# Weight splits, rotation additions and normalisations placed anew in an eight-core adaLN transformer block

### Which function is being tuned?

```python
mod = (silu(c) @ wmod).reshape(2, 6, 1, 512)          # sa, ca, ga, sb, cb, gb; |ga|, |gb| >= 0.25
h = layernorm(x) * (1 + ca) + sa
q, k = rope(h @ wq), rope(h @ wk)                     # 32 and 8 heads of 128
v = h @ wv
attn = softmax(where(j <= i and j > i - 128, q k^T / sqrt(128), lowest))
x = x + ga * ((attn @ v) @ wo)
h = layernorm(x) * (1 + cb) + sb
x1, x2 = split(h @ w12.T + b12)
x = x + gb * ((silu(x1) * x2) @ w3.T + b3)
```

### Which lines change?

The second weight piece of a slot is split ahead of the rotation's addition. In the opening the subtraction of `dT` stands before splits 4 and 5, and ScalarE swaps key head 1 before it copies `dT`. Merge and maximum of slot 1 are done within slot 0, and the third piece of slot 1 is split before merge and maximum of slot 2. The gate arithmetic of slot 11 stands before its late splits, ScalarE normalises slot 12 in GpSimd's place, modulation blocks 10 to 15 are dealt anew to slots 9 to 15, and the last product (`last_down`) finishes one half of its columns before it begins the other.

```diff
@@ -92,13 +92,13 @@
 MOD_KINDS = [1, 0, 2, 5, 3, 4]
 CA, SA, GA, GB, SB, CB = (KT * i for i in range(6))
 
-MOD_USED = {2: [0], 3: [1, 2], 4: [3], 5: [4, 5], 6: [6], 8: [7, 8], 9: [9], 10: [10, 11], 11: [12, 13], 14: [14, 15]}
+MOD_USED = {2: [0], 3: [1, 2], 4: [3], 5: [4, 5], 6: [6], 8: [7, 8], 9: [9, 10], 10: [11, 12], 14: [13, 14], 15: [15]}
 MOD_SLOT = {b: u for u, blocks in MOD_USED.items() for b in blocks}
 MOD_BUFS = 4
 
 MOD_LOADS = {u: [b for b in MOD_SLOT if u == (MOD_SLOT[b - MOD_BUFS] + 1 if b >= MOD_BUFS else 0)] for u in range(UNITS)}
 
-ACT_NORMS = [*range(1, 11), UNITS - 3, UNITS - 2]
+ACT_NORMS = [*range(1, 11), *range(UNITS - 4, UNITS - 1)]
 
 NORM_FIRST = (1, 2, 7, 8)
 
@@ -616,12 +616,19 @@
                         last = nc.tensor.transpose(o[:, j * P:(j + 1) * P], ff[:, t, 1, m * P:(m + 1) * P], ident[:])
                     last.then_inc(f_tr, 1)
 
-            def down(t):
+            def last_down():
 
                 pe.wait_ge(f_silu, 1)
                 pe.wait_ge(f_x4, 1)
-                for i in range(len(x4_banks[t])):
-                    down_part(t, i, len(x4_banks[t]))
+                width = D // 2
+                for j, o in enumerate(down_banks[1]):
+                    for m in range(KT):
+                        if j == 0 and m % 2 == 0:
+                            pe.wait_ge(f_lo, parts_before[1] + m // 2 + 1)
+                        piece, at = ("w3", m // 2), (m % 2) * 512 + j * width
+                        last = mm3(o[:, 0:width], x4T[:, 0, m, P:2 * P], x4T[:, 1, m, P:2 * P],
+                                   part_of(piece, 0, at, width), part_of(piece, 1, at, width), m == 0, m == KT - 1)
+                    last.then_inc(f_down, 1)
 
             def down_part(t, i, n):
 
@@ -665,7 +672,7 @@
             down_part(0, 0, 2)
             x4_trans(1)
             down_part(0, 1, 2)
-            down(1)
+            last_down()
 
         @block.scalar
         def _(act):
@@ -770,9 +777,9 @@
             split(2)
             split(3)
             swap(("K", 0))
+            swap(("K", 1))
             act.wait_ge(d_sub, 2)
             nc.scalar.copy(dT[:, 0], d32[:]).then_inc(d_hi, 1)
-            swap(("K", 1))
             split(4)
             split(5)
             swap(("Q", 0, 0))
@@ -1044,14 +1051,14 @@
             cosines(("K", 0))
             cosines(("K", 1))
             rope_add(("K", 0))
-            split(4)
-            rope_add(("K", 1))
-            split(5)
             dve.wait_ge(d_hi, 1)
             nc.vector.tensor_tensor(dT[:, 1], d32[:], dT[:, 0], ALU.subtract).then_inc(d_done, 1)
+            rope_add(("K", 1))
+            split(4)
+            split(5)
             cosines(("Q", 0, 0))
+            cosines(("Q", 0, 1))
             split(6)
-            cosines(("Q", 0, 1))
             rope_add(("Q", 0, 0))
             rope_add(("Q", 0, 1))
             value_lo(("V", 1, 0))
@@ -1087,7 +1094,7 @@
             for u in range(UNITS):
                 if 3 <= u <= LATE:
                     result_lo(u - 2)
-                if u != 2:
+                if u not in (1, 2):
                     merge(u)
                     row_max(u)
                 if u > LATE:
@@ -1097,10 +1104,11 @@
                 if u == 0:
                     rope_add(to_add.pop(0))
                 if u in SOONER:
-                    for b in MOD_USED.get(u, ())[:1]:
+                    ahead = UNITS - 1 - u
+                    for b in MOD_USED[u][:ahead]:
                         late_block(b)
                     recip(u)
-                    for b in MOD_USED.get(u, ())[1:]:
+                    for b in MOD_USED[u][ahead:]:
                         late_block(b)
                 split(SPLITS[u][0])
                 jobs = list(SLOT_JOBS[u])
@@ -1111,12 +1119,19 @@
                 if u not in (*EXPS_FIRST, *SOONER):
                     recip(u)
 
+                if u == 11:
+                    gates()
                 if u not in SOONER:
                     for b in MOD_USED.get(u, ()):
                         late_block(b)
+                behind = list(SPLITS[u][1:])
+                if behind and u not in SOONER:
+                    split(behind.pop(0))
                 while to_add:
                     rope_add(to_add.pop(0))
-                behind = list(SPLITS[u][1:])
+                if u == 0:
+                    merge(1)
+                    row_max(1)
                 if behind:
                     split(behind.pop(0))
                 for name in jobs:
@@ -1126,18 +1141,16 @@
                 for name in to_add:
                     rope_add(name)
                 to_add = []
+                for n in behind:
+                    split(n)
                 if u == 1:
                     merge(2)
                     row_max(2)
                     p_lo(1)
-                for n in behind:
-                    split(n)
-                if u == 11:
-                    gates()
                 if u == UNITS - 4:
                     dve.wait_ge(b_hi, 1)
                     nc.vector.tensor_tensor(b12_hl[:, 1, :], b12_sq[:], b12_hl[:, 0, :], ALU.subtract).then_inc(b_lo, 1)
-                if u == 14:
+                if u == UNITS - 1:
                     dve.wait_ge(mod_late_done, 4 * KT)
                     nc.vector.tensor_scalar(modc[:, CB:CB + KT], modc[:, CB:CB + KT], 1.0, None, ALU.add).then_inc(mod_one, 1)
```

### What did one profiled run look like?

How to read it: one execution, slowest core, us unless ns; L and a number is a source line. 1 busy time by engine, 2 the same in 40 slices (tenths; PEclk the granted TensorE clock), 3 DMA queues, 4 the chain that set the end, 5 groups by cost and what they waited for, 6 DMA issues and landing times.

```text
span 215.2 us, 4514 instructions; the slowest of 8 cores (214.4 to 215.2 us)
## 1 busy us (share of the span) xinstructions
PE 204.4 (95%) x1223; PEld 180.9 (84%) x1223; DVE 173.1 (80%) x312; ACT 153.2 (71%) x361; POOL 79.7 (37%) x83
## 2 busy tenths in 40 slices
PE   6899999799869999999999999999998999999993
PEld 3698999799859898999999999999987887787783
DVE  3789799967799886996868986988999787796644
ACT  2676989696986969887799779868768779623110
POOL 3310356244461443426153352547344224321400
PEclk9999999999999999999999999999999999999999
DMA  6899896249436636654543357652437624000002
GB/s 136 202 368 330 280 302 211 97 99 288 132 108 203 204 105 191 194 154 154 209 132 145 97 135 259 189 151 99 160 137 225 177 96 147 0 2 0 3 0 99
DMA packets 12382, 33.48 MB, mean 156 GB/s; under 512 B 1595, under 2 KB 2371, under 8 KB 12358
## 3 DMA queue, kind: packets, MB, share of 16 engines
q1 hardware_dynamic: 9376, 27.80, 41.0%
q10 hardware_dynamic: 2982, 5.40, 8.3%
HBM read 32.65 MB, written 0.54 MB: 154 GB/s over the span
## 4 chain that ended last, share of the span: by engine, by line
PE 64%; DVE 13%; ACT 9%; issue 8%; DMA 2%; POOL 2%; ACTq 1%; DVEq 0%; POOLq 0%
PE pP L339 6%; PE pP L341 6%; PE pP L340 6%; PE pS L425 6%; PE pY L479 5%; PE pY L481 5%; PE pY L485 5%; DVE wr L903 3%; PE pTr L450 3%; PE pAv L441 3%; PE pAv L439 3%; PE pAv L438 3%; DMA xs<-x_tiles 2%; PE pP L597 2%; ACT pr L717 1%
## 5 line engine op out<-in xcount | busy, mean ns | idle before, releaser
L1260 POOL TENSOR_SCALAR_AFFINE_SELECT pm<-pT 128x512 fp32r<-128x512 f32 x32 | 33.4, 1045 | 64.8 <-ACT pT L708 45.1
L903 DVE TENSOR_TENSOR wr<-stage,wr 128x1024 fp32r<-128x1024 f32 x43 | 54.4, 1270 | 2.1 <-ACT wr L677 1.7
L677 ACT CAST wr<-stage 128x1024 fp32r<-128x1024 f32 x44 | 46.2, 1059 | 1.0 <-issue 0.9
L339 PE MATMUL pP<-hT,wr 128*128 128x256 f32 (+1 forms) x128 | 38.0, 297 | 1.4 <-DVE wr L903 1.1
L341 PE MATMUL pP<-hT,wr 128*128 128x256 f32 (+1 forms) x128 | 37.0, 289 | 0.0
L340 PE MATMUL pP<-hT,wr 128*128 128x256 f32 (+1 forms) x128 | 37.0, 289 | 0.0
L717 ACT ACTIVATE pr<-pS,mx 128x128 f32<-128x128 f32 x64 | 22.8, 373 | 6.1 <-DVE mx L946 5.8
L339 PEld LDWEIGHTS pP<-hT,wr 128*128 128x128 f32 x128 | 24.4, 191 | 2.0 <-issue 2.0
L1272 POOL TENSOR_TENSOR rB<-rB,tabQ 128x512 f32<-128x512 f32 x16 | 22.4, 1401 | 9.3 <-ACT rB L688 9.3
L479 PE MATMUL pY<-wr,oT 128*128 128x512 f32 x60 | 23.8, 397 | 1.7 <-DVE wr L903 1.7
L340 PEld LDWEIGHTS pP<-hT,wr 128*128 128x128 f32 x128 | 24.4, 191 | 0.0
(11 more groups left out here) (236 smaller groups left out, 485.2 us busy)
## 6 DMA issues: line engine op xcount, KB each, us to landing
stage<-weight_pieces SPq DMA_DIRECT2D x44, 512.0 KB, 4.6
mod_first<-wmod_blocks SPq DMA_DIRECT2D x8, 256.0 KB, 8.2
mod_late<-wmod_blocks ACTq DMA_DIRECT2D x8, 256.0 KB, 4.2
mod_more<-wmod_blocks ACTq DMA_DIRECT2D x8, 256.0 KB, 5.5
stage<-weight_pieces SPq DMA_DIRECT2D x4, 256.0 KB, 7.9
xs<-x_tiles SPq DMA_DIRECT2D x3, 256.0 KB, 4.2
grow<-gate_rows ACTq DMA_DIRECT2D x1, 512.0 KB, 4.9
tabK<-rope_tables SPq DMA_DIRECT2D x1, 384.0 KB, 10.1
```

The source lines that it names most:

```text
L339: nc.tensor.matmul(o, hi_l, hi_r, start=start, stop=False, skip_group_check=True)
L677: nc.scalar.copy(wr[:, n % RING, 0, :], stage[:, n % STAGES, :]).then_inc(w_hi, 1)
L903: nc.vector.tensor_tensor(wr[:, n % RING, 1, :], stage[:, n % STAGES, :], wr[:, n % RING, 0, :], ALU.subtract).then_inc(w_lo, 1)
L1260: nc.gpsimd.affine_select(out=pm[:, part], in_=pT[:, part], compare_op=op, fill=0.0, base=0, pattern=[[0, G], [sign, P]], channel_multipli ...
```

### What were the times without the change?

| what | value |
|---|---|
| time, median of 3 runs | 217.5 us (217.45 to 217.95) |
| time of the profiled execution | 217.01 us |
| its span, slowest core | 215.2 us (cores 214.4 to 215.2) |
| granted TensorE clock, by core | 0.998 to 1.000 |
| PE busy | 204.4 us, 95% of the span |
| DVE busy | 173.1 us, 80% |
| ACT busy | 153.2 us, 71% |
| POOL busy | 79.7 us, 37% |
| chain that ended last | PE 64%, DVE 13%, ACT 9%, issue 8% |

### Faster or slower?

New time over old: 1.0033, so close to no change.

| what | before | after |
|---|---|---|
| time, median of 9 runs each | 217.95 us (217.39 to 218.45) | 218.54 us (218.11 to 219.31) |
| ratio after / before | | 1.0033, 95% interval 1.0017 to 1.0049 |
| time of the profiled execution | 217.01 us | 218.67 us |
| its spans by core | 214.4 to 215.2 us | 215.5 to 217.0 us |
| granted clock by core | 0.998 to 1.000 | 0.992 to 1.000 |

The account below looks back on a forecast made before the run. TensorE, busy for 95% of the span, was taken as the bound. Terms 0.9 + 1.5 + 0.5 + 0.2 sum to 3.1 us; with part expected lost to new waits, the forecast was 214.8 us, range 213.6 to 216.4.

Parts of the forecast that it names:

- Slots 3 to 10: TensorE has no gap there and a rotation added some 1.2 us later is needed only in a later slot: 0.
- Slots 0 to 2: Second output-weight piece of group 0 split 1.5 to 2 us earlier, 0.8 us charged for later work: net 1.5 us gained.
- The opening: ScalarE's earlier swap brings VectorE to the split of piece 7 about 1 us earlier: 0.9 of 1.13 us gained.
- The wait of some tenths at the value projection V(1,0): In the opening, splits 4 and 5 follow the subtraction of dT, so V(1,0) may wait some tenths of a us.
- Slot 12: ScalarE normalises and GpSimd's queue is bypassed, against a gap of 0.55 us near 163: 0.5 us gained.
- The last product: In the tail, the first half of the last bank pair, finished earlier, no longer pushes the second: 0.2 us gained.
- The contrary case of the prediction: Splits 4, 5 late for V(1,0); later additions open 1 us gaps in slots 0-3 and once later; about 218.5 us.
- Slower: Whole kernel slower than before by over 0.3%: chance 0.08, against 0.82 for faster and 0.10 for within 0.3%.

### Why was the prediction wrong?

The main cause of the outcome is that two weight splits were put in VectorE's list ahead of work that TensorE needs sooner, and that each of them first waits for a high part which ScalarE writes late. With only one of the two exchanges made in the kernel before (second split of a slot ahead of the rotation's addition) the kernel took 220.59 us, 1.1% more, and 1.48 us of gap appeared behind slot 7 (near 114 to 118 us by core), where TensorE had had none. With the second splits of the changed kernel behind the additions again, the third split of slot 1 behind the first slot's attention result, and all else of the change kept, it took 216.69 us, 0.6% less than the kernel before. So the rest of the change, taken together, gains; the two exchanges took more than that.

**Slots 3 to 10 were put at 0, and this is the first step that failed.** The prediction said that these slots have no gap on TensorE and that an addition some 1.2 us later is needed only in a later slot. Slot 7 made a gap of 1.47 us, and the kernel in which all additions were back in front was 1.5 us faster than the one in which only those of slots 1 and 8 were (217.39 and 218.90 us). Two sizes were wrong. The addition of slot 7 did not move by the 1.2 us of a split but by 1.9 us against the cosines (from 1.5 to 3.4 us behind them), because the split first waited 1.54 us for ScalarE, which normalises before it writes the high part there. And the slack was smaller. The projections alternate between two accumulator banks, and a slot with a second job (the value projection V(2,1) in slot 7, key head 4 in slot 1) uses up the other bank, so that the next slot's first projection needs the bank of this slot's rotation. In slot 7 of the kernel before that projection started only 0.39 us after the addition's end. Slots 3, 5, 6, 9 and 10 have a second job too, and there the prediction held: on the slowest cores the time between was 1.3 to 3.1 us before, the additions moved by 1.1 to 1.8 us, and no gap came. That TensorE showed no gap said that the slack was not negative, not how large it was; it could have been read from the kernel before, slot by slot.

**Slots 0 to 2 were put at 1.5 us gained, and lost 0.5 us instead.** The prediction saw that the third split of slot 1 would come earlier and relieve a gap of 1.7 us, and charged 0.8 us for what came behind it. It did not look at what the change put that split in front of: the cosines of key head 4 and `result_lo(0)`, the subtraction with which VectorE forms the low part of the first slot's attention result. Nor did it charge the addition of slot 1, which is held by the second split as that of slot 7 is and made the gap near 55 us (1.8 to 2.2 us by core). Gaps between 48 and 70 us went from 2.29 to 2.78 us on core 4. Putting the additions back alone left them at 2.85 us: the wait moved to the third matmul of the first output projection, which needs `result_lo(0)`. Only with the third split behind `result_lo(0)` and the addition of key head 4 as well, yet still ahead of the mask merge of slot 2, did they fall to 1.17 us. That is 1.1 us less than before, so 0.4 us under the term, and it shows that most of what the prediction looked for could be had, in another order than the change's.

**The opening was put at 0.9 us, and its mechanism was right, though not the whole of it.** ScalarE's swap ahead of its copy cut VectorE's idle time before the second key head's cosines from 1.27 to 0.21 us, and the gap of 1.13 us went on every core. The prediction had no term for the subtraction of `dT`, which now runs before GpSimd begins the query sines and took 1.23 us in place of 2.32 us. On the slowest cores VectorE reached the split of piece 7 1.5 us earlier, counted from its split of piece 2, where about 1 us was forecast; which of the two parts the gap needed was not tried. The opening's new order, made alone in the kernel before, gave 0.7 us (ratio 0.9966, 0.9941 to 0.9991). The wait of some tenths at the value projection V(1,0), which the prediction allowed for, stood in the changed kernel on core 5 alone, with 0.68 us.

**Slot 12 was put at 0.5 us.** The gap of 0.55 us behind GpSimd's normalisation went, but 0.24 us appeared near 157 behind an addition and 0.32 us near 181 before the transposes that follow GpSimd's last normalisation, so about 0 net. Neither gap stood in the kernel before with the second split first alone, so other parts of the change made them; none of those was undone by itself, but the rows point to two. The gate arithmetic of slot 11 now stands ahead of its splits and additions. With all additions back in front it took 1.6 us on five cores, where 0.48 us of gap stood near 157, and 3.4 us on the other three, where the gap was 1.15 us. And VectorE now reduces the last modulation block (181.12 to 181.81 us on the slowest core) beside GpSimd's last normalisation, which took 0.32 us longer, as much as the gap. The timelines of POOL, first the kernel before on core 1, then the kernel after on core 2:

```profile
179.75 1.04 POOL L1265 TENSOR_TENSOR pr<-pr,rs 128x512 f32<-128x512 f32 x1 [0.17 <-DVE rs L951]
```

```profile
181.35 1.36 POOL L1278 TENSOR_TENSOR pr<-pr,rs 128x512 f32<-128x512 f32 x1 [0.17 <-DVE rs L958]
```

**The last product was put at 0.2 us.** From the transposes near 181 to the end core 0 took 34.04 us against 34.20. In the timeline of DVE of the kernel after on the slowest core, the first half is now done before the second arrives, and VectorE waits 0.48 us for that one:

```profile
212.55 0.42 DVE L1238 TENSOR_TENSOR fin<-pP,grow 128x256 f32<-128x256 f32 x1
213.08 0.43 DVE L1240 TENSOR_TENSOR fin<-fin,x1b 128x256 f32<-128x256 f32 x1
213.99 0.42 DVE L1238 TENSOR_TENSOR fin<-pP,grow 128x256 f32<-128x256 f32 x1 [0.48 <-PE pP L341]
```

In gaps and tail on core 0 the sum is 1.13 gained in the opening, 0.50 lost near 55 to 65, 1.47 lost near 114, 0 from 157 to 181, 0.16 gained at the end: 0.7 us lost, where the ratio says 0.3% of 218 us. The contrary case of the prediction came to the measured time, about 218.5 us, and named later additions that open one gap early and one later, which is what happened; its other cause, V(1,0) waiting for splits 4 and 5, showed on one core of eight. Slower was given a chance of only 0.08.

### What carries over to other kernels?

Before an operation is put ahead of another in an in-order list, look at what the moved one itself waits for: its price to those behind is its wait plus its length, less what they waited before: here 1.54 + 1.2 - 0.8 = 1.9 us and not 1.2 us. An engine that shows no gap may stand close to one; the slack is read from the time between the release of a buffer and its next use, for each slot by itself: here 0.39 us in slot 7 and 1.3 to 3.1 us in five slots of the same form. When one wait is removed and the time hardly moves, look for the same idle time under another name before the theory is given up: here the gaps of the first slots stayed at 2.8 us when the additions alone were put back, and fell to 1.2 us only when the third split was moved too.

### What did the runs show of the hardware?

**The granted clock fell after the long gaps, on some cores, at a price that depended on what followed.** The windows of the kernel after on core 2 (us, then busy time of PE, PEld, DVE, ACT and POOL with counts, granted clock, DMA share, GB/s), after a gap of 2.24 us:

```profile
56.00:58.00 2.00, 1.03 (x8) 1.06 (x9) 0.72 (x2) 1.98 (x5) 0.97 (x1) 0.95 0.22 33
58.00:60.00 2.00, 2.00 (x11) 2.00 (x11) 1.97 (x3) 1.36 (x2) 0.80 (x1) 0.50 0.62 234
60.00:62.00 2.00, 2.00 (x12) 1.91 (x11) 1.53 (x4) 0.00 (x0) 0.00 (x0) 0.70 0.49 119
62.00:64.00 2.00, 2.00 (x11) 1.65 (x10) 2.00 (x3) 1.54 (x9) 0.99 (x1) 1.00 0.40 156
```

and the windows of the same kernel on core 0, after a gap of 1.80 us:

```profile
56.00:58.00 2.00, 2.00 (x19) 2.00 (x19) 1.44 (x2) 1.90 (x3) 0.51 (x1) 1.00 0.63 240
58.00:60.00 2.00, 2.00 (x13) 1.52 (x11) 1.66 (x4) 0.00 (x0) 0.28 (x1) 1.00 0.55 152
```

A granted clock of 0.50 is the lower of the two levels, 1.2 GHz. This agrees with the Trainium skill, "TensorE: Matmul & The Clock Gate", Part 1, What's actually happening, which says that a gate passes half or all of the clock by how busy the engine has lately been. On core 6 TensorE had stood idle for the same 2.24 us, and the clock stayed at 1.00 there. The fall cost the changed kernel nothing: from the projection after the gap near 56 to the one after the gap near 114 core 2 took 58.32 us (56.97 to 115.29) and core 0 took 58.30 us (55.51 to 113.81), and the gaps of 0.51 and 0.48 us on core 0 do not stand on core 2, where the slower matmuls fill that time. How the two came out even was not taken apart further. In the kernel before with the second split first alone no such gaps followed, and there the fall was paid. It came on seven cores; core 0, with the longest gap of 2.27 us, was spared. The same stretch took 58.18 us on core 1 (57.59 to 115.77), whose clock was 0.50 from 58 to 60, against 56.74 us on core 0 (57.81 to 114.55), whose clock stayed at 1.00. These 1.4 us, on top of the 1.48 us gap near 114, are why that kernel lost more than the sum of its gaps.

**The same subtraction took half the time when GpSimd was idle.** The timelines of DVE, first the kernel before on core 1, then the kernel after on core 2:

```profile
29.95 2.32 DVE L1051 TENSOR_TENSOR dT<-d,dT 128x1024 fp32r<-128x1024 f32 x1
```

```profile
26.71 1.23 DVE L1055 TENSOR_TENSOR dT<-d,dT 128x1024 fp32r<-128x1024 f32 x1
```

Before, GpSimd formed sines from 29.40 to 33.43 us beside it; after, it had ended its key sines at 26.81 us and began the next at 29.85 us. GpSimd paid too: its second query sines took 2.28 us beside the subtraction and 1.29 us after the change. The Trainium skill, "SBUF — State Buffer", section "SBUF: two separate sides", says that VectorE and GpSimd share one pair of ports which one instruction holds to its end and that a VectorE operation with two SBUF inputs contends for it with a GpSimd operation that reads SBUF; the trace agrees. The contention with the next split stayed: the split of piece 6, at 32.80 us before and 32.40 us after, took 1.71 and 1.76 us beside the sines, where an undisturbed one takes 1.2 us.
